# The 257th key of a cross attention taken out of the batch loop, and a shared expert's tiles dealt out five and three

## The chip, the cores and the metric

The kernel is one program on one core of a Trainium2 chip. Its time is device microseconds of one launch; three runs of the kernel before lie between 1725.35 and 1731.73 us, with a median of 1728.91 us. Engine names are those of the profile: PE is TensorE (matmuls; PEld its weight loads), DVE VectorE, ACT ScalarE, POOL GpSimd, SP the engine that issues most DMAs.

## The reference, cut to what matters

The program is a two-layer perceiver: x is 32 batches of 32 tokens, 1024 tokens by 512 features. Six stages follow each other, each adding to x: a cross attention to a context, a linear attention with an MLP, a self attention with a dense mixture of eight experts, a second cross attention, a second self attention, and a routed mixture (top 2 of 8) with a shared expert. The change is in the fourth stage and at the edges of the sixth.

Fourth stage (16 heads of 32, a context of 257 keys for each batch):

```
q = (LN(x) @ wq.T), k = (ctx @ wk.T), v = (ctx @ wv.T)      split into 16 heads of 32
scores = where(mask, q k^T / sqrt(32), -1e9)                32 queries x 257 keys, each head and batch
out = softmax(scores) @ v                                   back to 1024 x 512
x = x + out @ wo_w.T + wo_b
```

Sixth stage:

```
routed = sum over the two best experts e of weight[e] * (silu(x w1[e]) w2[e])
shared = sigmoid(x @ shared_gate_w) * ((silu(gate) * up) @ shared_down)
x = x + routed + shared
```

## The kernel before, in words

Tokens lie in T = 8 tiles of 128; features in C = 4 chunks of 128. Large products are done in three float32r passes: an operand is split into a high part (a cast on ACT) and a low part (a subtraction on DVE), and `split_product` (L837 to L839) adds high*high, high*low and low*high into one PSUM bank. Small products are plain float32 matmuls; the trace shows each of those as two records. Weights come as units of 128x2048 values (1 MB): SP loads them raw (`load_unit`), ACT makes the high part (`split_high`, `next_after`), DVE the low part (`split_low`).

The engines run lists of instructions written out by hand, each in its own order. What binds them is a plan (`plan()`), which gives every PE result ("job") its PSUM banks, the engine that drains it, and the number of the semaphore step at which it is ready. PE waits for a bank until the job before it in that bank is drained.

Fourth stage, per batch b of 32, with the work on batch b-1 woven in (PE's order in one turn of the loop):

- `k4`: keys of b, 4 x 4 x 3 passes of 256 columns; `v4` part 0: values of its first 128 keys, 12 passes of 512 columns
- `p4`: the probabilities of b-1 (256 keys) turned, 8 transposes (L1225); ACT copies them out (L1645)
- `l4`: the 257th column of the probabilities of b-1 turned to one row, 4 transposes (L1230); ACT copies it out (L1647)
- `v4` part 1: 12 passes; `s4`: scores of b, 16 matmuls on 32x32 pieces of the array with 257 columns (L1240)
- `o4`: output of b-1. For each of four groups of heads: 8 matmuls with 128 keys by 32 columns (L1256), then 4 with one key (L1258), all with 32 columns of queries.

DVE meanwhile copies values out of PSUM (L2274), masks the scores (L2279, L2281), takes the maximum (L2282, L2283), waits for ACT's four exponentials (L1653), and scales them by the reciprocal sum (L2287, L2288). That last step releases `p4` of the next turn. The keys and the values of the 257th key are made for all batches at once before and in the first turn (`kl`, `vl`); SP copies one row of these values (`VL[v]`) to a one-row buffer per batch (`vrow`, L789), after waiting for `o4` of two batches before, in the same queue that loads the next contexts and writes zeros to the scatter area.

After the loop, with unit 3.o (the output weight, already loaded) split at the last turn, `x4` multiplies each token tile by it (12 passes), DVE adds it to x and normalises, PE transposes (`turn`).

Sixth stage: tokens are scattered to expert order by indirect DMAs (POOL), and 23 tiles of 128 slots follow, each: transposes of the gathered tile (`xt`), product with w1 (`m1`), transposes of the hidden tile (`mt`), product with w2 (`m2`). The shared expert's last product (`os`, one token tile of 12 passes each, added to x by DVE's `weighted`, L2223) is done for four token tiles before the expert tiles, while scatter and expert weights arrive, and for four after them, while the last results are scattered. At the end DVE adds two gathered results to each token tile (L2438, 16 instructions), and SP stores it.

Of the kernel before, what the change touches and what calls it, by code (L numbers as in the profile page):

```python
# [17 lines left out]
P = 128  # L18
D = 512
# [16 lines left out]
NVR = 2  # L36
# [7 lines left out]
NXS, NHS, NYS = 3, 2, 3  # L44

# [17 lines left out]
       "row_of": (7 * P + E * E, PB), "pos": (7 * P + E * E + PB, 1)}  # L63
NCON = 7 * P + E * E + PB + 1


def constants():
# [12 lines left out]
    con[:, -1 - PB:-1] = (np.arange(P)[:, None] // SEQ) == np.arange(PB)  # L80
    con[:, -1] = np.arange(P) % SEQ
# [95 lines left out]
def plan():  # L177
# [119 lines left out]
    for b in range(BATCH + 1):  # L297
# [5 lines left out]
        if b >= 1:  # L303
            J.add(("p4", b - 1), "act", banks=2, at=4)
            J.add(("l4", b - 1), "act", at=6)
# [47 lines left out]
    for t in range(TG):  # L353
        J.add(("os", t), "dve", unit="5.down")
    J.add(("xt", 0), "dve", split=True)
# [9 lines left out]
    for t in range(TG, T):  # L365
        J.add(("os", t), "dve", unit="5.down.again")
# [3 lines left out]
def build(nc, x, ctx, ctx_t, ctx_last, mask, units, vecs, rows, scalars, small, small2, jbd, con, dis, meta, xs_dram, yt_dram, meta_dram, out):  # L370
    J = plan()

    with ExitStack() as stack:
# [61 lines left out]
        dec = sb("dec", [P, 8, R])  # L435
# [92 lines left out]
        vrow_in = [sem(f"vrow_in{i}") for i in range(NVR)]  # L528
# [103 lines left out]
        pl4 = sc[:, 1024:2048].rearrange("p (n d) -> p n d", n=2)  # L632
        vrow = XN
        Z = pool_area[:, 4 * 4096 - D:]
        assert o <= 4 * 4096 - D
# [49 lines left out]
        def _(sp):  # L685
            experts = units[EXPERT_ROW:EXPERT_ROW + 2 * E].rearrange("(e w) p c d -> e w p c d", w=2)

            def load_unit(u):
                if earlier(u, raw_slot) is not None:
                    sp.wait_ge(w_split, earlier(u, raw_slot) + 1)  # L690
                elif u >= TILE0:
                    sp.wait_ge(dve_drained, J.drain["su", G - 1, C - 1][1])
                if u < TILE0:
# [84 lines left out]
            for b in range(BATCH):  # L778
# [3 lines left out]
                if b == 1:  # L782
                    sp.wait_ge(act_drained, J.drain["vl",][1])
                    sp.wait_ge(ready, J.ready["t5", T - 1])
# [9 lines left out]
            v = BATCH - 1  # L794
            sp.wait_ge(ready, J.ready["o4", v - NVR])
            sp.dma_start(vrow[0:1, v % NVR, :], VL[v:v + 1, :]).then_inc(vrow_in[v % NVR], 16)
# [28 lines left out]
        def _(pe):  # L825
# [377 lines left out]
            for b in range(BATCH + 1):  # L1203
# [14 lines left out]
                if b >= 1:  # L1218
# [24 lines left out]
                if b >= 1:  # L1243
                    wait(("l4", v))
                    wait(("v4", v, 1))
                    pe.wait_ge(vrow_in[v % NVR], 16 * (v // NVR + 1))
                    wait_banks(("o4", v))
                    bk = banks(("o4", v))
                    for hb in range(C):
                        for k in range(KT + 1):  # L1250
                            for hl in range(HG):
# [7 lines left out]
                    mm.then_inc(ready, 1)  # L1259

# [3 lines left out]
            turn(lambda t: token_major(("x4", t), wo4, T1, t), "t7", lambda ms: feature_major(("q5",), wait_unit("4.q"), T1, 0, ms),  # L1264
# [92 lines left out]
            shared_out("5.down", range(TG))  # L1357
# [21 lines left out]
            transpose_in(0)  # L1379
            for i in range(NT + 1):  # L1380
# [11 lines left out]
            shared_out("5.down.again", range(TG, T))  # L1392

        @block.scalar
        def _(act):
# [232 lines left out]
            for b in range(BATCH + 1):  # L1628
# [11 lines left out]
                if b == BATCH:  # L1640
                    next_after("3.v")
# [858 lines left out]
```

## Time and profile before

| what | value |
|---|---|
| median of three runs | 1728.91 us |
| the profiled execution's own time | 1731.42 us |
| its span, first to last instruction | 1729.6 us |
| mean granted clock of PE | 0.967 of full speed |
| PE busy | 1623.1 us, 94% of the span, 16830 matmul records |
| DVE / ACT / POOL busy | 54% / 37% / 11% |
| chain that ended last, by engine | PE 81%, DVE 8%, issue 5%, ACT 3%, DMA 2% |

A timeline row gives the start, the length from first start to last end, the engine, line and operation, what is written from what, its shape, the number of records that were merged into the row, and in brackets the idle time before it with what ended it. Matmuls overlap: a record is longer than the step to the next one. The chain of waits is the view that shares out the time with no overlap.

### The profile page before, as it was taken

The numbers are of one execution on the slowest core, as the hardware profiler recorded it, in microseconds if no ns is written. First come the engines' busy times: TensorE is split into PE (matmuls) and PEld (weight loads), VectorE is DVE, ScalarE is ACT, GpSimd is POOL, SyncE is SP. The second block draws the span as 40 slices with busy tenths as digits, with TensorE's granted clock in tenths as the row PEclk, the third lists the DMA queues.
The fourth block names the chain that finished last, engine by engine and source line by source line (L and its number), as shares of the span: only waits on it lengthen the run. The fifth ranks groups of instructions, "written<-read, shape, count | busy, mean of one in ns | idle before, by whom it ended". The sixth has DMA issues, their size and how long they took to land.

```text
span 1729.6 us, 37845 instructions
## 1 busy us (share of the span) xinstructions
PE 1623.1 (94%) x16830; PEld 1308.5 (76%) x16830; DVE 940.7 (54%) x1369; ACT 645.9 (37%) x1138; POOL 193.3 (11%) x168
## 2 busy tenths in 40 slices
PE   6888799999999999999999999999979998989996
PEld 3634678888777788878888888888868776778885
DVE  5412775335457574463545555545545266568985
ACT  3211054334534311122344333343333412338982
POOL 1300520000000000040000000000004000083221
PEclk9999789999999999999999999999989998999998
DMA  5398001111010111111111111111020100089995
GB/s 218 140 353 308 1 25 55 49 49 56 25 52 28 49 47 48 46 57 39 49 56 57 57 57 45 49 51 38 26 80 25 55 4 28 2 300 362 409 407 188
DMA packets 60673, 172.57 MB, mean 100 GB/s; under 512 B 7280, under 2 KB 24192, under 8 KB 50016
## 3 DMA queue, kind: packets, MB, share of 16 engines
q1 hardware_dynamic: 53536, 153.86, 24.6%
q0 software_dynamic: 3664, 10.27, 1.5%
q10 hardware_dynamic: 3312, 6.03, 1.0%
q8 instruction: 133, 2.18, 0.5%
q14 instruction: 28, 0.23, 0.0%
HBM read 151.68 MB, written 18.39 MB: 98 GB/s over the span
## 4 chain that ended last, share of the span: by engine, by line
PE 81%; DVE 8%; issue 5%; ACT 3%; DMA 2%; POOL 1%; SPq 1%; DVEq 0%; ACTq 0%; POOLq 0%
PE PS L837 22%; PE PS L839 21%; PE PS L838 21%; PE PS L1256 2%; PE PS L1096 2%; PE PS L1225 2%; PE PS L1258 1%; PE PS L993 1%; PE PS L1240 1%; PE PS L1363 1%; PE PS L852 1%; PE PS L972 1%; DVE bns L1830 1%; PE PS L1110 1%; PE PS L1230 1%
## 5 line engine op out<-in xcount | busy, mean ns | idle before, releaser
L1761 POOL TENSOR_TENSOR rs<-ve,half 128x1 f32<-128x1 f32 (+1 forms) x64 | 46.7, 729 | 1337.5 <-DVE ve L1850 1020.3
L837 PE MATMUL PS<-T1h,Wh 128*128 128x512 f32 x480 | 191.7, 399 | 3.9 <-issue 3.9
L838 PE MATMUL PS<-T1l,Wh 128*128 128x512 f32 x480 | 190.1, 396 | 0.0
L839 PE MATMUL PS<-T1h,Wl 128*128 128x512 f32 x480 | 189.7, 395 | 0.0
L1902 DVE TENSOR_TENSOR Wl<-W,Wh 128x2048 fp32r<-128x2048 f32 x45 | 103.9, 2312 | 113.5 <-ACT Wh L1412 113.3
L837 PE MATMUL PS<-CTh,Wh 128*128 128x256 f32 x512 | 149.4, 292 | 2.4 <-ACT SCP L1626 2.4
L839 PE MATMUL PS<-CTh,Wl 128*128 128x256 f32 x512 | 146.0, 285 | 0.0
L838 PE MATMUL PS<-CTl,Wh 128*128 128x256 f32 x512 | 146.0, 285 | 0.0
L2274 DVE COPY pool_area<-PS 128x512 f32<-128x512 f32 x64 | 44.3, 692 | 170.6 <-PE PS L839 170.6
L837 PE MATMUL PS<-Wh,B1h 128*128 128x512 f32 x336 | 132.8, 395 | 0.0
L839 PE MATMUL PS<-Wh,B1l 128*128 128x512 f32 x336 | 131.0, 390 | 0.0
L838 PE MATMUL PS<-Wl,B1h 128*128 128x512 f32 x336 | 130.9, 389 | 0.0
L1412 ACT CAST Wh<-W 128x2048 fp32r<-128x2048 f32 x45 | 85.9, 1909 | 119.7 <-PE PS L839 110.9
L837 PEld LDWEIGHTS PS<-T1h,Wh 128*128 128x128 f32 x480 | 92.1, 192 | 23.0 <-issue 4.0
L839 PEld LDWEIGHTS PS<-T1h,Wl 128*128 128x128 f32 x480 | 92.0, 192 | 19.8
L838 PEld LDWEIGHTS PS<-T1l,Wh 128*128 128x128 f32 x480 | 92.1, 192 | 18.9
L837 PE MATMUL PS<-Wh,CTh 128*128 128x512 f32 x256 | 103.4, 404 | 0.0
L837 PEld LDWEIGHTS PS<-CTh,Wh 128*128 128x128 f32 x512 | 99.2, 194 | 4.1 <-issue 2.9
L839 PE MATMUL PS<-Wh,CTl 128*128 128x512 f32 x256 | 100.2, 391 | 0.0
L838 PE MATMUL PS<-Wl,CTh 128*128 128x512 f32 x256 | 100.1, 391 | 0.0
L838 PEld LDWEIGHTS PS<-CTl,Wh 128*128 128x128 f32 x512 | 99.4, 194 | 0.0
L839 PEld LDWEIGHTS PS<-CTh,Wl 128*128 128x128 f32 x512 | 99.3, 194 | 0.0
(352 smaller groups left out, 3473.9 us busy)
## 6 DMA issues: line engine op xcount, KB each, us to landing
W<-units_dram SPq DMA_DIRECT2D x54, 1024.0 KB, 4.9
pool_area<-units_dram SPq DMA_DIRECT2D x19, 1024.0 KB, 7.7
pool_area<-ctx_t_dram SPq DMA_DIRECT2D x32, 512.0 KB, 4.2
T1f<-ctx_dram SPq DMA_DIRECT2D x25, 512.0 KB, 7.3
SCP<-units_dram SPq DMA_DIRECT2D x9, 1024.0 KB, 7.8
H<-ctx_t_dram SPq DMA_DIRECT2D x15, 516.0 KB, 8.5
T1f<-ctx_t_dram SPq DMA_DIRECT2D x12, 516.0 KB, 8.0
xs_dram<-pool_area SPq DMA_DIRECT2D x23, 256.0 KB, 2.5
```

What stands on the lines that cost most here:

```text
L837: nc.tensor.matmul(out_, a[0], b[0], start=first, stop=False)
L838: nc.tensor.matmul(out_, a[0], b[1], start=False, stop=False)
L839: return nc.tensor.matmul(out_, a[1], b[0], start=False, stop=last)
L852: mm = nc.tensor.transpose(o_[:, c * P:(c + 1) * P], src(t)[:, c * P:(c + 1) * P], ident)
L972: mm = nc.tensor.matmul(banks(("s", t))[j * SEQ:(j + 1) * SEQ, 0:KEYS], QK[:, c, b * SEQ:(b + 1) * SEQ], CT[b % NCT][:, c, 0:KEYS], start= ...
L1096: mm = nc.tensor.matmul(bk[js, hl, hb * SEQ:(hb + 1) * SEQ], a_, k[hs, hb, ts], start=(i == 0), stop=(i == len(pairs) - 1))
L1225: mm = nc.tensor.transpose(bk[:, k, hl * P:(hl + 1) * P], S4[v % 2][:, hl, k * P:(k + 1) * P], ident)
L1256: nc.tensor.matmul(out_, Vb[v % 2][:, k, hs], PT4[v % 2][:, k, ps], start=(k == 0), stop=False)
L1412: nc.scalar.copy(high_w(u), raw(u)).then_inc(w_high, 1)
L1761: nc.gpsimd.tensor_tensor(rs[:, t, 0:n], ve[:, t, 0:n], half[:, 0:n], ALU.pow).then_inc(power_ready, 1)
L1902: nc.vector.tensor_tensor(low_w(u), raw(u), high_w(u).bitcast(F32), ALU.subtract).then_inc(w_split, 1)
L2274: nc.vector.tensor_copy(Vb[b % 2][:, k, :], banks(("v4", b, k))).then_inc(dve_drained, 1)
```

## The change: what it does

- **257th key.** In the loop, `l4` (transposes, ACT copy), the 16 one-key matmuls of `o4` and SP's 32 row copies are gone. `o4` waits for `p4` in place of `l4`. Instead, DVE keeps the scaled probability of the 257th key in `last_probs` (one instruction on 128x4 values per batch, ahead of the large scaling, which now covers 256 keys); every eighth batch it transposes these in 32x32 blocks and spreads them over the batches of their group by a constant mask (`last_key`, one product of 128x256 values).
- In the second turn PE transposes the last values (`vlt`, 4 transposes of 32x128), and DVE spreads them over heads (`values_turned`, 128x512 values).
- In the turn of b = 31, after `o4` of batch 30, PE multiplies these spread values with the raw output weight 3.o (`m4`, 4 results of 4 float32 matmuls, each 128x32 by 512 columns, in four column strips); ACT copies the four results after the exponentials of the last batch.
- Each `x4` tile gets one more float32 matmul, 128x128 by 512 columns: spread probabilities times `m4`.
- SP's load of unit 4.k, into the raw slot of 3.o, waits for the last `m4`. The split of unit 4.q comes after the last `o4` and its drain, on ACT and on DVE (before: ahead of them).
- **Shared expert.** `SHARED = 5`: three `os` tiles, then the transposes of the first gathered tile, then two more `os` tiles; three remain behind the expert tiles. ACT makes the first gathered tile's high part before the second expert unit's; DVE its low part before the second unit's, and adds the two later `os` tiles after that.

```diff
         if b >= 1:
             J.add(("p4", b - 1), "act", banks=2, at=4)
-            J.add(("l4", b - 1), "act", at=6)
+        if b == 1:
+            J.add(("vlt",), "dve", at=6)
...
+        if b == BATCH - 1:
+            for p in range(NPL):
+                J.add(("m4", p), "act", at=(0, 1, 3, 6)[p])
...
+                if earlier(u, raw_slot) == UNIT["3.o"]:
+                    sp.wait_ge(ready, J.ready["m4", NPL - 1])
...
-                if b >= 1:
-                    v = b - 1
-                    if v >= NVR:
-                        sp.wait_ge(ready, J.ready["o4", v - NVR])
-                    sp.dma_start(vrow[0:1, v % NVR, :], VL[v:v + 1, :]).then_inc(vrow_in[v % NVR], 16)
...
-                    wait_banks(("l4", v))
-                    bk = banks(("l4", v))
-                    for hl in range(HG):
-                        mm = nc.tensor.transpose(bk[0:1, hl * P:(hl + 1) * P], S4[v % 2][:, hl, KT * P:KEYS], ident)
...
-                                if k < KT:
-                                    nc.tensor.matmul(out_, Vb[v % 2][:, k, hs], PT4[v % 2][:, k, ps], start=(k == 0), stop=False)
-                                else:
-                                    mm = nc.tensor.matmul(out_, vrow[0:1, v % NVR, hs], pl4[0:1, v % 2, ps], start=False, stop=True)
+                                mm = nc.tensor.matmul(out_, Vb[v % 2][:, k, hs], PT4[v % 2][:, k, ps], start=(k == 0), stop=(k == KT - 1))
...
+                if b == BATCH - 1:
+                    u = UNIT["3.o"]
+                    pe.wait_ge(w_full[raw_slot(u)], 16 * fills(u))
+                    wait(("vlt",))
+                    for p in range(NPL):
+                        wait_banks(("m4", p))
+                        for hb in range(C):
+                            mm = nc.tensor.matmul(banks(("m4", p))[hb * SEQ:(hb + 1) * SEQ, :], VLT[:, hb, p * NBL:(p + 1) * NBL, :],
+                                                  raw(u)[:, hb, :], start=True, stop=True)
+                        mm.then_inc(ready, 1)
...
+            def context_out(t):
+
+                p, cols = t * PB // NBL, slice(t * P % (NBL * SEQ), t * P % (NBL * SEQ) + P)
+                wait_banks(("x4", t))
+                for c in range(C):
+                    split_product(banks(("x4", t)), cut(T1, slice(None), c, tok(t)), cut(wo4, slice(None), c, slice(None)), c == 0, False)
+                wait(("m4", p))
+                pe.wait_ge(last_ready, p + 1)
+                nc.tensor.matmul(banks(("x4", t)), last_spread[:, p, cols], M4[:, p, :], start=False, stop=True).then_inc(ready, 1)
...
-            shared_out("5.down", range(TG))
+            shared_out("5.down", range(SHARED - 2))
...
             transpose_in(0)
+            shared_out("5.down", range(SHARED - 2, SHARED))
...
-            shared_out("5.down.again", range(TG, T))
+            shared_out("5.down.again", range(SHARED, T))
...
+                if b == BATCH - 1:
+                    for p in range(NPL):
+                        act.wait_ge(ready, J.ready["m4", p])
+                        nc.scalar.copy(M4[:, p, :], banks(("m4", p))).then_inc(act_drained, 1)
+            next_after("3.v")
...
+            def last_key(p):
+
+                fence()
+                link(nc.vector.transpose(last_turned, last_probs.rearrange("p b l -> p (b l)")))
+                nc.vector.tensor_tensor(last_spread[:, p, :].rearrange("p (b q) -> p b q", b=NBL), bc(last_turned.unsqueeze(1), P, NBL, SEQ),
+                                        bc(con_("batch_of").unsqueeze(2), P, NBL, SEQ), ALU.mult).then_inc(last_ready, 1)
...
-                nc.vector.tensor_tensor(S, S, bc(tiny[:, 1, 8:8 + C].unsqueeze(2), P, C, KEYS), ALU.mult).then_inc(prob_ready, 1)
-            next_after("3.v")
-            o4_drain(BATCH - 1)
+                step(nc.vector.tensor_tensor(last_probs[:, b % NBL, :], S[:, :, KT * P], tiny[:, 1, 8:8 + C], ALU.mult))
+                S_keys = S[:, :, 0:KT * P]
+                nc.vector.tensor_tensor(S_keys, S_keys, bc(tiny[:, 1, 8:8 + C].unsqueeze(2), P, C, KT * P), ALU.mult).then_inc(prob_ready, 1)
+                if b % NBL == NBL - 1:
+                    last_key(b // NBL)
+            o4_drain(BATCH - 1)
+            next_after("3.v")
...
             split_low(TILE0)
-            for t in range(2):
-                weighted(("os", t), t, E)
-            split_low(TILE0 + 1)
-            for t in range(2, TG):
+            for t in range(SHARED - 2):
                 weighted(("os", t), t, E)
             low_tile(("xt", 0), (XTh, XTl), 0)
+            split_low(TILE0 + 1)
+            for t in range(SHARED - 2, SHARED):
+                weighted(("os", t), t, E)
```

## Rows read from the trace of the kernel before

**Rows 1.** Timeline, PE, one turn of the loop; columns as said above

```profile
1040.63 1.03 PE L1225 MATMUL PS<-cst,pool_area 128*128 128x128 f32 x8
...
1045.45 0.35 PE L1256 MATMUL PS<-pool_area 128*32 128x32 f32 x16
...
1045.92 0.33 PE L1256 MATMUL PS<-pool_area 128*32 128x32 f32 x16
1046.18 0.26 PE L1258 MATMUL PS<-SCP,XN 1*32 1x32 f32 x8
...
1047.29 0.38 PE L837 MATMUL PS<-CTh,Wh 128*128 128x256 f32 x1
...
1055.89 1.03 PE L1225 MATMUL PS<-cst,pool_area 128*128 128x128 f32 x8
```

**Rows 2.** Chain of waits, same turn: start, share of the chain in us, what

```profile
1041.66 0.44 PE PS L1230 x4
...
1045.80 0.19 PE PS L1258 x8
```

**Rows 3.** One line's instructions, L1256: ns min/median/max, first and last start

```profile
L1256 PE MATMUL PS<-pool_area x2048: 196/196/262, 816.4 to 1289.9; 128*32 128x32 f32 x187
```

**Rows 4.** Stretches: length, busy of PE, PEld, DVE, ACT, POOL; clock; DMA

```profile
796.00:1276.40 480.40, 480.36 (x6633) 410.92 (x6631) 248.88 (x311) 183.29 (x434) 0.00 (x0) 1.00 0.16 50
...
1291.20:1296.70 5.50, 5.50 (x13) 4.34 (x14) 0.00 (x0) 0.00 (x0) 0.00 (x0) 0.50 0.00 0
```

**Rows 5.** Timeline, DVE, the same turn as rows 1

```profile
1049.49 0.17 DVE L2283 TENSOR_SCALAR tiny<-tiny 128x4 f32<-128x4 f32 x1
...
1052.02 1.23 DVE L2288 TENSOR_TENSOR pool_area<-pool_area,tiny 128x1028 f32<-128x1028 f32 x1
```

**Rows 6.** Timeline, PE, the end of the loop

```profile
1276.10 0.26 PE L1258 MATMUL PS<-SCP,XN 1*32 1x32 f32 x8
1284.31 1.97 PE L1225 MATMUL PS<-cst,pool_area 128*128 128x128 f32 x8 [7.95 <-DVE pool_area L2288]
...
1287.84 0.44 PE L1256 MATMUL PS<-pool_area 128*32 128x32 f32 x16 [0.71 <-ACT SCP L1647]
...
1291.20 0.77 PE L837 MATMUL PS<-Wh,T1h 128*128 128x512 f32 x1 [0.76 <-issue]
```

**Rows 7.** Timeline, ACT, the end of the loop

```profile
1286.31 1.01 ACT L1645 COPY pool_area<-PS 128x1024 f32<-128x1024 f32 x1 [1.75 <-PE PS L1225]
```

**Rows 8.** Timeline, PE, float32 matmuls of 512 columns in two other stages

```profile
122.72 1.94 PE L993 MATMUL PS<-T1f,pool_area 128*32 128x512 f32 x12 [1.43 <-ACT pool_area L1519]
...
1363.00 7.03 PE L1272 MATMUL PS<-pool_area,jb 128*128 128x512 f32 x16
```

**Rows 9.** Timeline, PE, start of the expert tiles

```profile
1550.45 0.79 PE L837 MATMUL PS<-Wh,XTh 128*128 128x512 f32 x1 [4.65 <-DVE XTl L1915]
...
1557.97 0.50 PE L837 MATMUL PS<-W6h,XTh 128*128 128x512 f32 x1 [0.69 <-DVE XTl L1915]
```

**Rows 10.** Timeline, DVE, start of the expert tiles

```profile
1546.19 2.29 DVE L1902 TENSOR_TENSOR W6l<-pool_area,W6h 128x2048 fp32r<-128x2048 f32 x1 [3.45 <-ACT W6h L1412]
1548.40 1.40 DVE L2223 SCALAR_TENSOR_TENSOR X<-PS,cw,X 128x512 f32<-128x512 f32 x2
1549.72 0.68 DVE L1915 TENSOR_TENSOR XTl<-PS,XTh 128x512 fp32r<-128x512 f32 x1
1550.31 2.28 DVE L1902 TENSOR_TENSOR W6l<-pool_area,W6h 128x2048 fp32r<-128x2048 f32 x1
```

**Rows 11.** Timeline, DVE, the end of the program

```profile
1711.88 0.75 DVE L2223 SCALAR_TENSOR_TENSOR X<-PS,cw,X 128x512 f32<-128x512 f32 x1 [1.97 <-PE PS L839]
1714.60 0.75 DVE L2223 SCALAR_TENSOR_TENSOR X<-PS,cw,X 128x512 f32<-128x512 f32 x1 [1.97 <-PE PS L839]
1715.46 0.75 DVE L2438 SCALAR_TENSOR_TENSOR X<-H,tiny,X 128x512 f32<-128x512 f32 x1
```

**Rows 12.** DMA issues at 1707.3 to 1707.8 us: size, us to landing

```profile
pool_area<-yt_dram SPq DMA_DIRECT2D x1, 512.0 KB, 4.9
```

More of the change, by code:

```diff
@@ L35 @@
 NC4 = 2
-NVR = 2
+NBL = 8
+NPL = BATCH // NBL
 NR = 2
@@ L79, in constants @@
     con[:, 7 * P:7 * P + E * E] = (f < e).astype(np.float32).reshape(1, -1)
-    con[:, -1 - PB:-1] = (np.arange(P)[:, None] // SEQ) == np.arange(PB)
-    con[:, -1] = np.arange(P) % SEQ
+    rows = np.arange(P)[:, None]
+    for name, value in (("row_of", rows // SEQ == np.arange(PB)), ("pos", rows % SEQ), ("batch_of", rows % SEQ // HG == np.arange(NBL))):
+        a, n = CON[name]
+        con[:, a:a + n] = value
     return con
@@ L352, in plan @@
         features(("su",), "dve", "5.up", g, True)
-    for t in range(TG):
+    for t in range(SHARED):
+        if t == SHARED - 2:
+            J.add(("xt", 0), "dve", split=True)
         J.add(("os", t), "dve", unit="5.down")
-    J.add(("xt", 0), "dve", split=True)
     for i in range(NT + 1):
@@ L364, in plan @@
             J.add(("mt", i), "dve", split=True)
-    for t in range(TG, T):
+    for t in range(SHARED, T):
         J.add(("os", t), "dve", unit="5.down.again")
@@ L527, in build @@
         ownlast = sem("ownlast")
-        vrow_in = [sem(f"vrow_in{i}") for i in range(NVR)]
+        last_ready = sem("last_ready")
         stored = sem("stored")
@@ L1226, in _ @@
                     mm.then_inc(ready, 1)
-                    wait_banks(("l4", v))
-                    bk = banks(("l4", v))
-                    for hl in range(HG):
-                        mm = nc.tensor.transpose(bk[0:1, hl * P:(hl + 1) * P], S4[v % 2][:, hl, KT * P:KEYS], ident)
+                if b == 1:
+                    wait(("vl",))
+                    wait_banks(("vlt",))
+                    bk = banks(("vlt",))
+                    for hb in range(C):
+                        mm = nc.tensor.transpose(bk[:, hb * BATCH:(hb + 1) * BATCH], VL[0:BATCH, hb * P:(hb + 1) * P], ident[0:BATCH, 0:BATCH])
                     mm.then_inc(ready, 1)
@@ L1243, in _ @@
                 if b >= 1:
-                    wait(("l4", v))
+                    wait(("p4", v))
                     wait(("v4", v, 1))
-                    pe.wait_ge(vrow_in[v % NVR], 16 * (v // NVR + 1))
                     wait_banks(("o4", v))
@@ L1249, in _ @@
                     for hb in range(C):
-                        for k in range(KT + 1):
+                        for k in range(KT):
                             for hl in range(HG):
@@ L1645, in _ @@
                     nc.scalar.copy(PT4[v % 2], banks(("p4", v), 2)).then_inc(act_drained, 1)
-                    act.wait_ge(ready, J.ready["l4", v])
-                    nc.scalar.copy(pl4[0:1, v % 2, :], banks(("l4", v))[0:1, :]).then_inc(act_drained, 1)
                     act.wait_ge(ready, J.ready["o4", v])
@@ L1726, in _ @@
                 load_tile(i)
-            for k in range(2):
-                split_high(TILE0 + k)
+            split_high(TILE0)
             def high_tile(key, dst, i):
@@ L1735, in _ @@
             load_tile(NXS)
-            for k in range(2, NW6):
+            for k in range(1, NW6):
                 split_high(TILE0 + k)
@@ L2264, in o4_drain, with values_turned @@
                                         T1h[:, :, qs].bitcast(F32), ALU.subtract).then_inc(dve_drained, 1)
+            def values_turned():
+                dve.wait_ge(ready, J.ready["vlt",])
+                src = banks(("vlt",))[:, 0:C * BATCH].rearrange("p (c b) -> p c b", c=C)
+                nc.vector.tensor_tensor(VLT, bc(src.unsqueeze(3), P, C, BATCH, HG),
+                                        bc(con_("row_of").unsqueeze(1).unsqueeze(1), P, C, BATCH, HG), ALU.mult).then_inc(dve_drained, 1)
+            def last_key(p):
[3 more added lines that the diff above has]
+                                        bc(con_("batch_of").unsqueeze(2), P, NBL, SEQ), ALU.mult).then_inc(last_ready, 1)
             low_context(0)
@@ L2428, in _ @@
                     split_low(TILE0 + 2 * i + 4)
-            for t in range(TG, T):
+            for t in range(SHARED, T):
                 weighted(("os", t), t, E)
```

29 lines of the change are left out of this document (15 added, 14 removed).

## The prediction

> **What bounds the kernel now.** I read the page first (parts 1, 2 and 4): PE is busy 94% of the span and holds 81% of the chain, so an edit counts by what it takes from or adds to PE's own line of work, or to the few places where PE stands still. Then, by stage, the stretches: in the fourth stage's loop PE is busy 480.36 of 480.40 us at full clock [rows 4]. The reader is to see that nothing else counts there: DVE is half idle, ACT more so. One turn takes 1055.89 - 1040.63 = 15.26 us [rows 1]. The timeline and the chain of one turn tell what the 257th key costs PE. PE's waits show the two holes that the change touches: 7.95 us at the end of the loop, before the last probabilities [rows 6], and 4.65 us before the first expert tile [rows 9].
>
> **The loop.** `l4` holds 0.44 us of the chain per turn [rows 2]. `o4` takes 1047.29 - 1045.45 = 1.84 us [rows 1]. A group of 16 records with 128 keys is 0.33 us long, of which the last record itself is 0.196 [rows 1, 3]: its 16 starts lie within 0.13. The one-key group begins 0.26 after the first of them [rows 1], so 0.13 passes in which nothing starts. Counted over a turn: four groups of 0.13, four one-key groups of 0.26 - 0.19 = 0.07 and eight such gaps of 0.13 (seven between groups, one to the next product) make 1.84, which is what the rows show. So the one-key products cost more than their 4 x 0.19 in the chain [rows 2]: each also makes a gap on its other side. Without them the four groups join: 0.15 for the first (0.35 long [rows 1]), 3 x 0.13, three joints of about 0.03 (an estimate: a few steps inside a group) and one gap, 0.77 in all. That saves 1.07, and with `l4` 1.51 per turn. Two bounds: 0.76 + 0.44 = 1.20 if the gaps stay, 1.6 if the joints cost nothing and the groups close up. I take 1.51, since the gaps stand only where the shape changes. The Trainium skill (TensorEngine Tiling (Array Packing), Tiling Modes, Key Properties) says that a change of tiling mode, not of the tile alone, drains TensorE. One key uses 32 of the rows, 128 keys use all, so by that rule seven of the eight gaps go; by the chain's shares alone they would stay. The timeline agrees with the rule. `o4` of 31 batches runs in such turns: 31 x 1.51 = 46.8 us.
>
> What could take the place of PE there: the scaled probabilities. L2288 ends at 1053.25, `p4` starts at 1055.89 [rows 1, 5], 2.64 us to spare. In the new turn `p4` comes 1.07 sooner after the scores, and one more DVE instruction on 128x4 values stands in the chain; the nearest row has 0.17 [rows 5], I take 0.2. 1.4 us are left. `last_key` stands behind the scaling, where DVE waits next for values that PE still has to make. SP loses 32 copies and the waits on `o4` before them, so contexts and zeros go out earlier; neither was waited for.
>
> **The last batch.** Here PE waits for the softmax, so the chain is DVE's and ACT's. It gains 0.2 (the same small instruction). `p4` of batch 31 is copied by 1287.32 [rows 7], while `o4` starts at 1287.84 behind the copy of the one row [rows 6]: -0.5. `o4` itself runs at half clock (the stretch after it has 0.50, the lower of TensorE's two levels, 1.2 GHz [rows 4]); I take -1.4, between 1.07 and twice that. Sum -1.7.
>
> **`m4`** falls into the hole before: 7.95, and 1.07 + 0.2 more, 9.2 us. A full float32 product of 512 columns takes 7.03 / 8 = 0.88 [rows 8]. If the four strips run side by side, 4 x 0.88 = 3.5 and all is hidden; if none does, 14.1, and 4.9 us stand out. The nearest row, with the same shape on four strips, has 12 records in 1.94 us where one after another would be 5.3 [rows 8]: I take 0. ACT's four copies stand where the split of 4.q stood, before `p4` is ready. That split now follows the last `o4` on ACT and DVE (2.29 there [rows 10]) and lies beside the first `x4` tile, which took over 5 us at half clock [rows 4]; 4.q is wanted only after `x4`. SP's load of 4.k waits some 3 us more; behind it stand a bias row and 4.v, for later stages.
>
> **`x4`** gets eight float32 products on PE's line, which nothing covers: 8 x 0.88 = +7.0. If the first one still runs at half clock, +7.9; less than 7.0 has no reason. **`vlt`**: four transposes of 32 columns, between 0 and the 0.44 of `l4`; I take +0.2.
>
> **The shared expert.** PE ends the first gathered tile's transposes at 1550.45 - 4.65 = 1545.80 [rows 9]; one tile of `os` is 1714.60 - 1711.88 = 2.72 [rows 11]. With five tiles in front PE would begin the first expert product at about 1548.5 without a wait: DVE makes that tile's low part before the second weight's split (1546.19 [rows 10]), which waits for its DMA. Next comes DVE's own order: that split ends at 1548.4, two `os` additions 1.4, two splits of 2.2, the second tile's low part 0.68 [rows 10]: 1554.9. The second expert product starts there, not at 1557.97 [rows 9]: -3.1, one tile of `os` further. At the end one tile less: -2.7, so L2438 could start at 1712.7 in place of 1715.46 [rows 11]; the first gathered pair lands then (issued by 1707.8, 4.9 later [rows 12]), so all of it counts, with nothing to spare. Sum -5.8; at least -2.7 (weights late in front), at most -6.5.
>
> **Sum.** -46.8 - 1.7 + 0 + 7.0 + 0.2 - 5.8 = -47.1. The profiled execution had 1731.4 (span 1729.6 and 1.8 around it): 1684.3. It lies 2.5 above the median of the three runs; against the median 1728.9 - 47.1 = 1681.8, say 1682.
>
> **Rivals.**
> - *The gaps stay*: what passes between groups is the time in which PE's queue brings up the next small products, not a change of shape. Then only the chain's shares go: 31 x 1.20 = 37.2, and 1691.5. For it: the first group of a turn is wider than the others [rows 1]. Against: 16 records start within 0.13 everywhere, and the gaps lie exactly at the changes.
> - *A rate per record*: `o4` takes time by its count of records, wherever they stand: 1.84 / 96 = 19 ns each, so 64 take 1.23, a turn saves 0.61 + 0.44 = 1.05, the loop 32.6, and 1696. Rows 1 and 3 speak against it: 9 ns from start to start inside a group. The Trainium skill (TensorE: Matmul & The Clock Gate, section "Wait — 56ns, not 53.3ns?") goes further and gives a floor of about 25 ns from start to start however few the columns; as an estimate from that page the loop would then save only some 17 us.
> - *The clock holds*: before, `x4` began with 5.5 us at half clock [rows 4] after the hole. `m4` fills a part of it. If PE stays at full clock, the last `p4` (1.97 long [rows 6]) loses 0.9, `o4` 0.3 and `x4` 2.7: 1678. Against: some 5 us of the hole remain, and small products follow.
> - *The front of the sixth stage gains nothing*, weights being late: 1685.
> - *Slower*: PE waits in every turn for L2288. The strided read of one column could make `last_probs` long, or `last_key` push it. From 1.4 us more in DVE's chain it takes over; at 1.4 + 1.5 the loop has lost its gain; the other terms sum to about 0, so slower by over 0.5% needs 3.2 us per turn, 1738 and more. Against: no DVE instruction on four values in the trace is near that [rows 5].
>
> **How the numbers follow.** Forecast 0.70 (its own range 1677 to 1688), gaps stay 0.14, clock holds 0.08, front gains nothing 0.04, a rate per record 0.02, slower 0.02. The range of 8 in 10 must take in the gaps' case with its own spread of 3 us upward, and the holding clock downward, with 4 us of spread between runs: 1674 to 1695. 0.5% of the time is 8.6 us, about what can be told from no change; all but the last case are faster by more: 0.97, 0.01, 0.02.
>
> **What would show it.** After: a turn of 13.75 us from `p4` to `p4` (14.06 if the gaps stay, 14.2 at a rate per record), PE still without idle time in the loop; `o4` at 0.77 in place of 1.84; 32 records of `m4` products inside the hole, which shrinks to some 5 us; `x4` rows with two float32 records of 0.43 each per tile; no idle time before the first expert product and one of some 3 us before the second; three `os` tiles behind. I am wrong if PE shows waits on L2288 in the loop, if `m4` ends after the last probabilities are there, or if DVE's last sixteen additions wait for the gathered pairs.

## The result, and the profile after

The changed kernel takes 1685.16 us (median of four runs, 1681.05 to 1692.88) beside 1729.6 for the kernel before: 0.976 of it, 95% interval 0.9729 to 0.9792. Forecast was 1682 with 1674 to 1695. Two further series of it, run later, gave 0.9735 (0.9714 to 0.9756) and 0.9756 (0.9738 to 0.9774). The profiled execution is the lowest of its four runs, 1681.05 with a span of 1679.3, so 50.3 of span lie between the two profiles and 44.4 between the medians; what follows keeps the two apart.

The page after, parts 1 and 4. PE's share stays, its busy time falls by 47.2 us from 1623.1, and it has 1100 records fewer:

```profile
PE 1575.9 (94%) x15730; PEld 1268.6 (76%) x15730; DVE 945.2 (56%) x1410; ACT 629.5 (37%) x1110; POOL 197.3 (12%) x168
...
PE 81%; DVE 8%; issue 5%; ACT 2%; DMA 2%; POOL 1%; SPq 1%; POOLq 0%; DVEq 0%; ACTq 0%
```

The timeline of PE after, one turn (the long products of 512 and 256 columns are left out):

```profile
1041.60 1.03 PE L1229 MATMUL PS<-cst,pool_area 128*128 128x128 f32 x8
...
1045.31 0.71 PE L1246 MATMUL PS<-pool_area 32*32 32x257 f32 x32
1045.96 0.78 PE L1260 MATMUL PS<-pool_area 128*32 128x32 f32 x64
1046.67 0.38 PE L841 MATMUL PS<-CTh,Wh 128*128 128x256 f32 x1
...
1055.27 1.04 PE L1229 MATMUL PS<-cst,pool_area 128*128 128x128 f32 x8
```

The turn is 1055.27 - 1041.60 = 13.67 us where it was 15.26 [rows 1]. The four groups of 16 records and the four one-key groups between them have become a single row of 64 records, 0.78 from first start to last end: no gap as long as those of [rows 1] stands inside it.

The end of the loop, PE and then DVE:

```profile
1223.63 0.78 PE L1260 MATMUL PS<-pool_area 128*32 128x32 f32 x64
1224.26 3.98 PE L1269 MATMUL PS<-W,XN 128*32 128x512 f32 x32
1233.56 1.97 PE L1229 MATMUL PS<-cst,pool_area 128*128 128x128 f32 x8 [5.31 <-DVE pool_area L2330]
1236.62 1.08 PE L1260 MATMUL PS<-pool_area 128*32 128x32 f32 x64 [1.10 <-ACT pool_area L1666]
1238.47 0.76 PE L841 MATMUL PS<-Wh,T1h 128*128 128x512 f32 x1 [0.76 <-issue]
...
1243.20 1.02 PE L1284 MATMUL PS<-H,pool_area 128*128 128x512 f32 x2
```

```profile
1223.70 2.28 DVE L1926 TENSOR_TENSOR Wl<-W,Wh 128x2048 fp32r<-128x2048 f32 x1
1225.90 1.22 DVE L2319 TENSOR_TENSOR pool_area<-PS,mk 128x1028 f32<-128x1028 f32 x1
...
1232.20 0.16 DVE L2328 TENSOR_TENSOR pool_area<-pool_area,tiny 128x4 f32<-128x4 f32 x1
1232.29 1.22 DVE L2330 TENSOR_TENSOR pool_area<-pool_area,tiny 128x1024 f32<-128x1024 f32 x1
1233.42 0.20 DVE L2300 STREAM_TRANSPOSE pool_area<-pool_area 128x32 f32<-128x32 f32 x1
1233.66 0.43 DVE L2301 TENSOR_TENSOR pool_area<-pool_area,cst 128x256 f32<-128x256 f32 x1
```

The 32 records of `m4` (L1269) lie in what was a wait of 7.95 [rows 6]; 5.31 are left. The same instruction of DVE ends the wait, with the new small one (L2328) in front of it and `last_key` (L2300, L2301) behind. Before all of that stands a 2.28 us split of the output weight: the wait for the last probabilities is DVE's work from that split on, with ACT's exponentials (a wait of 1.95) in its middle. The fourth result of `m4` starts 0.34 late, for a bank that the scores hold until DVE has masked them (L2319): without that the row is 3.64 long, as the run with the moved split further down shows.

The start of the expert tiles, PE, and the last additions, DVE:

```profile
1507.59 0.66 PE L1385 MATMUL PS<-cst,pool_area 128*128 128x128 f32 x4 [0.25 <-ACT pool_area L1765]
...
1510.02 0.50 PE L841 MATMUL PS<-W6h,XTh 128*128 128x512 f32 x1 [1.78 <-DVE XTl L1939]
```

```profile
1663.91 0.75 DVE L2247 SCALAR_TENSOR_TENSOR X<-PS,cw,X 128x512 f32<-128x512 f32 x1 [1.97 <-PE PS L843]
1664.77 0.75 DVE L2482 SCALAR_TENSOR_TENSOR X<-H,tiny,X 128x512 f32<-128x512 f32 x1
...
1670.91 0.75 DVE L2482 SCALAR_TENSOR_TENSOR X<-H,tiny,X 128x512 f32<-128x512 f32 x1 [0.26 <-DMA pool_area<-yt_dram]
```

The wait of 4.65 before the first expert product [rows 9] is gone, one of 1.78 before the second is there, and the last additions wait once, 0.26, for a gathered pair.

Where the 50.3 between the profiles come from, by windows with the same two instructions at their ends. Columns as in [rows 4]. First before: the output tiles (from the first `x4` product to the next stage's first float32 product, L1272), the fifth stage up to the first `os`, from there to the last expert tile's `m1`, and on to the first final addition. Then the same four after:

```profile
1291.20:1363.00 71.80, 71.80 (x321) 59.27 (x321) 28.27 (x50) 26.89 (x40) 18.21 (x16) 0.96 0.09 30
1363.00:1534.32 171.32, 157.41 (x3570) 124.78 (x3568) 96.55 (x179) 44.20 (x62) 22.19 (x25) 0.93 0.14 45
1534.32:1693.04 158.72, 153.32 (x745) 125.45 (x744) 134.72 (x97) 130.67 (x134) 60.87 (x37) 0.98 0.95 378
1693.04:1715.46 22.42, 20.07 (x91) 16.08 (x89) 8.42 (x9) 4.99 (x7) 3.88 (x3) 1.00 0.40 142
```

```profile
1238.47:1316.49 78.02, 78.02 (x337) 61.79 (x337) 30.64 (x51) 28.26 (x41) 18.36 (x16) 0.97 0.11 41
1316.49:1489.92 173.43, 158.97 (x3569) 126.04 (x3568) 96.50 (x179) 43.92 (x62) 22.20 (x25) 0.91 0.13 45
1489.92:1645.07 155.15, 153.12 (x757) 125.75 (x756) 135.46 (x98) 130.57 (x134) 64.64 (x37) 1.00 0.97 386
1645.07:1664.77 19.70, 17.35 (x79) 13.83 (x77) 7.67 (x8) 4.99 (x7) 3.87 (x3) 1.00 0.32 109
```

| stretch | before | after | difference |
|---|---|---|---|
| start to the first `p4` (not touched) | 811.6 | 808.7 | -2.9 |
| first `p4` to the first `x4` product | 479.6 | 429.8 | -49.8 |
| output tiles | 71.8 | 78.0 | +6.2 |
| fifth stage (not touched) | 171.3 | 173.4 | +2.1 |
| first `os` to the last `m1` | 158.7 | 155.2 | -3.6 |
| last `m1` to the first final addition | 22.4 | 19.7 | -2.7 |
| final additions to the end | 14.1 | 14.5 | +0.4 |

Two of the differences are not the change's by any edit, -2.9 and +2.1. In both stretches the granted clock moves from execution to execution: over all profiles of this case the first takes 808.7 to 815.6 at clocks of 0.96 to 0.97, the fifth stage 168.0 (clock 0.95) to 175.8 (clock 0.90), whatever kernel. The third window shows the same trap: before, its clock is 0.98, after, 1.00.

### The profile page after: what moved, and what is told of

Same layout as the page of the kernel before. It is cut to its first block, busy times and chain, and to the rows that moved or that the text cites. A ratio compares the mean times of both kernels' runs of the same rounds, so it can differ in the third digit from the quotient of the medians.

```text
span 1679.3 us, 35604 instructions
## 1 busy us (share of the span) xinstructions
PE 1575.9 (94%) x15730; PEld 1268.6 (76%) x15730; DVE 945.2 (56%) x1410; ACT 629.5 (37%) x1110; POOL 197.3 (12%) x168
## 4 chain that ended last, share of the span: by engine, by line
PE 81%; DVE 8%; issue 5%; ACT 2%; DMA 2%; POOL 1%; SPq 1%; POOLq 0%; DVEq 0%; ACTq 0%
PE PS L841 23%; PE PS L842 22%; PE PS L843 22%; PE PS L1100 2%; PE PS L1229 2%; PE PS L997 1%; PE PS L976 1%; PE PS L1260 1%; PE PS L1246 1%; PE PS L1385 1%; PE PS L856 1%; DVE bns L1854 1%; PE PS L1114 1%; ACT SCP L1473 1%; DVE Wl L1926 1%
## 5 line engine op out<-in xcount | busy, mean ns | idle before, releaser
L1672 ACT ACTIVATE pool_area<-pool_area,tiny 128x257 f32<-128x257 f32 x128 | 63.7, 499 | 109.8 <-DVE tiny L2323 109.8
```

The source lines that it names most:

```text
L1672: ins = nc.scalar.activation(S4[b % 2][:, hb, :], S4[b % 2][:, hb, :], ACT.Exp, bias=tiny[:, 7 + b % 2, hb:hb + 1], accum_out=tiny[:, 9 + ...
```

## The experiments

The twelve runs fall into four series. The runs of a series, and the kernel before beside them, share a chip; each ratio is to that kernel before.

**The two parts alone.** The changed kernel with four shared tiles in front and four behind, and the kernel before with five and three (the same lines the other way; ACT's and DVE's order go with them):

```diff
-            shared_out("5.down", range(SHARED - 2))
+            shared_out("5.down", range(TG))
...
             transpose_in(0)
-            shared_out("5.down", range(SHARED - 2, SHARED))
...
-            shared_out("5.down.again", range(SHARED, T))
+            shared_out("5.down.again", range(TG, T))
```

> The changed kernel with the shared expert's tiles back at four in front and four behind; the 257th key stays out of the loop. Theory (the parts add up): the stage with the key keeps its gain, so the turn stays at 13.67 us and the end of the loop as in the changed kernel, while the way from the first shared tile to the second expert product goes back from 20.1 to 23.65 us and the way from the last shared product to the first final addition from 9.2 to 11.94. That is 3.55 + 2.7 = 6.25 us more than the changed kernel: with 1685 there, about 1691, a ratio to before of 0.978. Rival (the front gains nothing because something later, weights or scatter, evens it out): 2.7 more only, 1688. Rival (the five-three split is worth nothing at all): 1685.

> The kernel before with only the shared expert's tiles dealt out five and three. Theory: -3.55 in front of the second expert product and -2.7 at the end, 6.2 in all: 1729.6 - 6.2 = 1723.4, ratio 0.9964. In the profile the second expert product starts 20.1 us after the first shared tile, not 23.65, and the first final addition comes 9.2 us after the last shared tiles begin to be worked off, not 11.9. Rival (the gathered pairs bound the end): only the 3.55, 1726, ratio 0.998. Rival (nothing): 1729.6.

The key alone: 1689.66, ratio 0.9778 (0.9764 to 0.9791), that is -38.4 us, the ratio's share of 1729. The tiles alone: 1724.75, 0.9981 (0.9970 to 0.9992), -3.3 us likewise and half of the 6.2 expected. Together 41.7, beside 41.5 for the changed kernel by its ratio of 0.976 (44.4 by the medians). The turn is 13.67 in the first and 15.27 in the second, so the parts don't disturb each other. The tiles' 0.9981 is also the number of the second run's rival, that the gathered pairs bound the end, but not for its reason: the windows show a gain at the end and hardly one in front. Windows from the first `os` to the last `m1`, and from there to the first final addition, of the key alone and then of the tiles alone:

```profile
1493.06:1649.53 156.47, 152.23 (x746) 124.71 (x744) 134.69 (x97) 130.56 (x134) 58.52 (x36) 0.99 0.96 381
1649.53:1671.95 22.42, 20.08 (x91) 16.10 (x89) 8.42 (x8) 4.99 (x7) 3.88 (x3) 1.00 0.41 143
```

```profile
1534.34:1689.50 155.16, 153.13 (x757) 125.87 (x756) 135.50 (x98) 130.71 (x134) 62.91 (x36) 1.00 0.96 385
1689.50:1709.35 19.85, 17.36 (x79) 13.84 (x77) 7.67 (x8) 4.99 (x7) 3.86 (x3) 1.00 0.33 111
```

The end is as expected, 22.42 against 19.85. The front is not: four tiles take 156.5 here, not 158.7. Over all profiles with four in front it is 158.7, 156.5, 156.9 and 156.9; with five, leaving out the two kernels at the end of this section, which change DVE's order there, 155.15, 155.16, 155.15, 155.9, 156.9, 157.7 and 158.4. The medians are 156.9 and 155.9: the front gains about 1, not 3.

**What the one-key products cost.** Two edits of the kernel before. One fills 127 more rows with zeros, so that the product has the shape of its neighbours; the other leaves it one row high and puts all sixteen behind the others:

```diff
-mm = nc.tensor.matmul(out_, vrow[0:1, v % NVR, hs], pl4[0:1, v % 2, ps], start=False, stop=True)
+mm = nc.tensor.matmul(out_, vrow[:, v % NVR, hs], pl4[:, v % 2, ps], start=False, stop=True)
```

> The kernel before, with its one-key products made over 128 rows, the other 127 holding zeros: the same 96 records per turn in the same order and the same transposes of the 257th column, but each product has the shape of its neighbours, 128x32 by 32 columns. Theory (the change of shape costs, not the record): the gaps of 0.13 and the 0.07 go, and the 96 records take 1.5 times the 0.78 us that 64 take in the changed kernel, 1.17 in place of 1.84. A turn goes from 15.27 to 14.6, the loop saves 31 x 0.67 = 21 us: 1709, ratio 0.988. Rival (a rate per record, 19 ns each wherever it stands): 1.84 as before, 1729.6, ratio 1.00. Rival (128 rows take longer to load than one): a turn above 15.27, over 1730.

```diff
-for hb in range(C):
-    for k in range(KT + 1):
+for ks in (range(KT), range(KT, KT + 1)):
+    for hb, k in itertools.product(range(C), ks):
         for hl in range(HG):
...
```

> The kernel before with the one-key products as they are (one row, 16 matmuls, 32 records), but all of them behind the 32 products with 128 keys, not four behind each group of eight: the same 96 records per turn with two changes of shape (into the one-key products and out of them) in place of eight. Theory (a change of shape costs some 0.12 us, a record 10 to 12 ns): o4 takes 0.6 for the 64 records, one gap, 0.2 to 0.3 for the 32 small ones and one gap to the next product, 1.1 in place of 1.84. The turn goes from 15.27 to about 14.5, 31 x 0.74 = 23 us: 1707, ratio 0.987. Rival (a one-key record is slow by itself, 0.26 for each eight): 0.6 + 4 x 0.26 + gap = 1.75, under 3 us, 1727.

Padded: 1698.49, 0.9838 (0.9821 to 0.9855), a larger gain than expected. In its profile 25.7 lie between the first and the last `p4` (446.95 in place of 472.68), 1.6 behind that, and 2.6 in the output tiles (69.2 in place of 71.8), whose clock was 1.00 in this execution and 0.96 before. With the one-key products behind the others: 1705.28, 0.9875 (0.9857 to 0.9894), where 0.987 was expected. The timeline of PE, first and last rows of `o4` in the padded kernel with the products on both sides of it (here L1257 has 128 keys and L1259 the padded one), then the other kernel:

```profile
1014.81 0.72 PE L1241 MATMUL PS<-pool_area 32*32 32x257 f32 x32
1015.46 0.34 PE L1257 MATMUL PS<-pool_area 128*32 128x32 f32 x15
1015.61 0.21 PE L1259 MATMUL PS<-SCP,XN 128*32 128x32 f32 x2
...
1016.24 0.26 PE L1259 MATMUL PS<-SCP,XN 128*32 128x32 f32 x7
1016.43 0.38 PE L838 MATMUL PS<-CTh,Wh 128*128 128x256 f32 x1
```

```profile
1019.05 0.78 PE L1256 MATMUL PS<-pool_area 128*32 128x32 f32 x64
1019.76 0.45 PE L1258 MATMUL PS<-SCP,XN 1*32 1x32 f32 x32
1020.14 0.38 PE L837 MATMUL PS<-CTh,Wh 128*128 128x256 f32 x1
```

From the first of them to the next product, the same 96 records take 1016.43 - 1015.46 = 0.97 where all have one shape, 1.09 with the one-key products behind and 1.84 with them between [rows 1]. The step to that next product, 128x128, is itself a change of shape (it takes 0.19 from the last one-key group, as long as from the others to the next group [rows 1]), so these are one, two and eight changes. From one to two is 0.12, from two to eight 0.75: 0.12 us for each change both times. Turns are 14.40, 14.52 and 15.27, so `o4` accounts for all of it. The record itself takes 8 ns: the padded kernel's 96 need 0.26 more than the changed kernel's 64 (0.97 and 0.71), both with one change. A rate per record is refuted, and so is a slow one-key record: 32 of them take 0.38 with the change behind them, 8 ns each without it.

**What stands on PE's line and what in its wait.** The output tiles without their float32 products, which leaves the 257th key out of the output, and `m4` made twice:

```diff
-                    split_product(banks(("x4", t)), cut(T1, slice(None), c, tok(t)), cut(wo4, slice(None), c, slice(None)), c == 0, False)
...
-                nc.tensor.matmul(banks(("x4", t)), last_spread[:, p, cols], M4[:, p, :], start=False, stop=True).then_inc(ready, 1)
+                    mm = split_product(banks(("x4", t)), cut(T1, slice(None), c, tok(t)), cut(wo4, slice(None), c, slice(None)), c == 0, c == C - 1)
+                mm.then_inc(ready, 1)
...
-                        for hb in range(C):
+                        for hb in (*range(C), *range(C)):
                             mm = nc.tensor.matmul(banks(("m4", p))
```

> The changed kernel without the eight float32 products of the output tiles, so the 257th key's part of the output is left out. Theory (they stand on PE's own line and nothing covers them): each tile takes 2.72 in place of 3.62 us, and the way from the first output tile to the next stage's first product goes from 78.0 to about 71.5: 6.2 to 7.0 us less, 1685 - 6.6 = 1678.4, ratio 0.9705. Rival (DVE's normalisation sets the pace of the tiles, PE's products lie beside it): under 3 us, 1682 or more.

> The changed kernel with the 16 products of m4 made twice over (the second time over the first, same values). Theory (they are hidden: PE waits for the last probabilities anyway): m4 takes 7.2 to 8 us in place of 4.0, PE's wait for the last probabilities shrinks from 5.3 to 1.3, and the time stays at that of the changed kernel within 0.5 us. The last p4 may then run at full clock: it and the half-clock stretch after it give back up to 4 us (the clock follows what PE did just before). Rival (no longer hidden, because ACT's copies of m4 come late and push p4's copy): +2 to +4 us between the last turns and the first output tile.

Without the products: 1676.08, 0.9704 (0.9691 to 0.9718). Its window of output tiles, and that of the changed kernel in the last series:

```profile
1239.11:1311.05 71.94, 71.94 (x321) 59.46 (x322) 30.64 (x51) 28.26 (x41) 18.36 (x16) 0.96 0.13 45
```

```profile
1240.14:1319.08 78.94, 78.94 (x336) 62.29 (x337) 30.64 (x51) 28.28 (x41) 18.36 (x16) 0.96 0.11 41
```

At an equal clock of 0.96 the eight products cost 7.0 us. PE is busy throughout, so nothing of DVE's normalisation shows. With `m4` twice: 1684.32, 0.9726 (0.9706 to 0.9746), beside 0.9735 for the changed kernel on that chip. PE's timeline with the doubled products:

```profile
1226.21 7.07 PE L1269 MATMUL PS<-W,XN 128*32 128x512 f32 x64
1235.52 1.56 PE L1229 MATMUL PS<-cst,pool_area 128*128 128x128 f32 x8 [2.23 <-DVE pool_area L2330]
```

The row is 3.1 us longer and the wait 3.1 us shorter: `m4` is free as long as the wait lasts. `p4` behind it takes 1.56 in place of 1.97: the clock over it is 0.65 here and 0.50 in the changed kernel.

**A sixth tile in front.**

```diff
-SHARED = 5
+SHARED = 6
```

> The changed kernel with six shared tiles in front of the expert tiles and two behind. In front PE now waits 1.78 us for the second tile's low part, so a sixth tile of 2.72 costs 0.95 there. Theory (at the end the gathered pairs land just in time with five): one tile less behind gains nothing, since the first final addition cannot start before its pair lands, DVE waits about 2.5 us for it; +0.9 in all, 0 to +1.5. Rival (PE still bounds the end): -2.7 there, -1.8 in all, and no wait on the pairs. From the profile: time from the second to the last expert product, and from the last expert product to the first final addition (19.7 in the changed kernel; 17.0 by the rival, 19.2 to 19.7 by the theory).

1689.37, 0.9748 (0.9729 to 0.9767), 3.7 more than the changed kernel on that chip. DVE at the end, and PE's waits from the first `os` on (line waited for, us in total, times, longest):

```profile
1670.50 0.75 DVE L2247 SCALAR_TENSOR_TENSOR X<-PS,cw,X 128x512 f32<-128x512 f32 x1 [1.97 <-PE PS L843]
1673.92 0.75 DVE L2482 SCALAR_TENSOR_TENSOR X<-H,tiny,X 128x512 f32<-128x512 f32 x1 [2.67 <-DMA pool_area<-yt_dram]
```

```profile
PE PS L841 <- DVE XTl L1939: 1.8, 1, 1.8
PE PS L841 <- DVE HTl L1939: 1.5, 1, 1.5
```

DVE waits 2.67 for the pair and only 0.16 of the moved tile's 2.72 is gained (19.54 from the last `m1` in place of 19.70): with five, the pairs were just in time. In front the expectation was wrong: the wait of 1.8 stays and the whole tile is paid. The edit puts the sixth tile ahead of the first gathered tile's transposes, and what ends that wait is a chain that starts there (ACT's cast, ACT's and DVE's split of the second unit, two additions, two splits, the second tile's low part). It moved by the same 2.72.

**The split on the chain, and a version with all of it.** First DVE's split of the output weight behind the last scaling:

```diff
-                if b == BATCH - 1:
-                    next_after("3.k")
                 dve.wait_ge(ready, J.ready["s4", b])
...
+                if b == BATCH - 1:
+                    next_after("3.k")
                 if b % NBL == NBL - 1:
```

> The changed kernel with one instruction moved: DVE's low part of the output weight (2.28 us) stands behind the scaling of the last batch's probabilities, not in front of that batch's masking. Theory (what PE waits for at the end of the loop is DVE's chain, and this split lies on it): the last probabilities come 2.2 us sooner, PE's wait of 5.3 us shrinks to about 3.1, the split is done by the time PE has made p4 and o4 of the last batch; -2.2 us, about 1683 beside 1685, and perhaps less half clock behind the shorter wait. Rival (the chain is the scores' and ACT's, the split lies beside it): wait still 5.3, same time. Rival (the split is now late for the first output tile): PE waits for it there, 0 to +1.

> The changed kernel once more on the same chip, as the measure for the three others of this call: 0.976 of the kernel before, between 0.973 and 0.979; a turn of 13.67 us.

1683.10, 0.9730 (0.9704 to 0.9755), beside 1685.71 and 0.9735: the time can't tell them apart. The profile can:

```profile
1232.62 1.97 PE L1229 MATMUL PS<-cst,pool_area 128*128 128x128 f32 x8 [3.66 <-DVE pool_area L2328]
```

The wait is 3.66 in place of 5.31 and the row of `m4` 3.64 in place of 3.98, and from the last but one `p4` to the last it takes 12.29 in place of 14.29. Then two more edits to it, and last the doubled `m4` as well:

```diff
-M4 = Hf[:, 0:NPL * D].rearrange("p (n d) -> p n d", n=NPL)
+M4 = nc.alloc_sbuf_tensor_at("M4", [P, NPL, D], F32R, offset=h_at)
-last_spread = area(last_at, NPL, NBL * SEQ)
+last_spread = nc.alloc_sbuf_tensor_at("last_spread", [P, NPL, NBL * SEQ], F32R, offset=area_at + 4 * last_at)
...
-            for k in range(2, NW6):
-                split_low(TILE0 + k)
+            split_low(TILE0 + 2)
...
                     low_tile(("mt", i), (HTh, HTl), i)
+                    if i == 0:
+                        split_low(TILE0 + 3)
```

> The changed kernel with three edits in three stretches. (a) The low part of the output weight behind the last scaling, as in the run before: -1.9 at the end of the loop. (b) The eight float32 products of the output tiles as float32r in one pass (both operands cast where they are written anyway): 0.23 in place of 0.87 each, so 78.0 to 72.9 us from the first output tile to the next stage's first product, -5.1; if a change of type between products costs something as a change of shape does, up to 8 x 0.25 less of it. (c) In front of the expert tiles DVE splits the fourth unit after the second gathered and the first hidden tile, not before: the wait of 1.8 us before the second expert product goes, -1.8; rival: the late split then holds up the fourth product and it is given back by the 22nd tile. Sum -8.8: 1676 to 1677 beside 1685, ratio 0.9685. If only (b) counts: 1680.

> The run before (low part behind the scaling, one float32r pass for the 257th key in the output tiles, the fourth unit's split later) with the products of m4 made twice over, to fill what is left of PE's wait. Theory (the clock follows what PE did just before): the wait of 3.7 us for the last probabilities goes to about 0.3, the last p4 and o4 of the loop and the first output tile run less at half clock, -1 us: 1678.5 where the run before had 1679.65 and the changed kernel 1685, ratio 0.9710. Rival (m4's second half now pushes ACT's copies and with them p4): +1 to +2.

> The changed kernel once more, beside the run with all edits on the same chip: 1685, ratio 0.975, so that the other is faster by 6 to 7 us. From the first shared tile to the last expert product 155.2 us where no stretch at half clock falls into it, up to 158 where one does.

The first: 1679.65, 0.9718 (0.9703 to 0.9733), where 1676 to 1677 was expected. Its window of output tiles, then one of its `x4` tiles' last products:

```profile
1243.59:1316.67 73.08, 73.08 (x328) 60.34 (x329) 30.65 (x51) 28.28 (x41) 18.38 (x16) 0.97 0.15 55
```

```profile
1248.44 0.40 PE L1284 MATMUL PS<-M,last_spread 128*128 128x512 f32 x1
```

One record of float32r in place of two of float32 gives back 4.9 of 5.1 expected. Edit (c) gave 0.35, not 1.8: the second expert product starts 19.75 after the first `os` in place of 20.10, because PE then waits 1.1 for ACT ahead of it. With `m4` twice: 1672.17 us, 0.9683 (0.9658 to 0.9707), beside 1685.37 and 0.9756 (0.9738 to 0.9774) for the changed kernel on the same chip. This version is faster than the kernel before and than the changed one, whose interval lies apart from its own. The end of its loop:

```profile
1231.24 7.07 PE L1269 MATMUL PS<-W,XN 128*32 128x512 f32 x64
1238.55 1.09 PE L1229 MATMUL PS<-cst,pool_area 128*128 128x128 f32 x8 [0.23 <-DVE pool_area L2328]
1240.74 0.76 PE L1260 MATMUL PS<-pool_area 128*32 128x32 f32 x64 [1.10 <-ACT pool_area L1666]
```

PE hardly stands still ahead of `p4`, and `p4` and `o4` now run at the higher clock (1.09 and 0.76 where the changed kernel has 1.97 and 1.08; the clock over them is 1.00 in place of 0.50). The output tiles still begin at the lower one (0.54 from 1242.23 to 1245.60). The first output product comes 3.7 after `p4`, not 4.9. The 13.2 between the medians is more than the 6 to 7 expected: the profiles show 2.0 for the split, 1.2 behind `p4` and 78.94 - 72.61 = 6.3 in the output tiles, 9.5 in all. Where the rest comes from is open, since the profiled execution (1680.37) is the slowest of the five, of which three lie between 1670.48 and 1672.17. Against the changed kernel's profile in this series (1684.93) it loses 5.3 up to the first `p4`, which no edit touches: 815.5 at clock 0.96 beside 810.2 at 0.97. The three fast executions had mean clocks of 0.973 to 0.976, the two others 0.966 and 0.967.

## Why the prediction was right, and where its sizes were off

The likeliest case came true, its mechanisms did but for the front of the sixth stage, and 1685 lies 3 above the forecast. That the sum fits so well is in part luck: from the first `p4` to the first `x4` product the change gained 1.5 more than forecast (49.8 beside 48.3), at the sixth stage 2.4 less. By its steps:

- *The loop*, 1.51 per turn: it is 15.27 - 13.67 = 1.60, the upper bound. `o4` takes 1046.67 - 1045.96 = 0.71, where 0.77 was worked out: the joints between groups (0.03 each) hardly exist. That is 1.13 of the 1.60; the rest, 0.47, went with `l4` (0.44). From the first `p4` to the last it is 472.68 - 424.84 = 47.8, close to 46.8, but otherwise made up: 30 turns of 1.60 are 48.0, `vlt` takes 0.55 of it back in its turn (0.2 was taken, 0.44 the bound), and the turn before the last `p4` gives only 0.4, since PE waits at its end. To count 31 turns was a slip of about 1.1.
- *Why the gaps go*: a change of shape costs 0.12 us, as the padded and the reordered products show, and the record 8 ns. The Trainium skill (TensorEngine Tiling (Array Packing), Tiling Modes, Key Properties) says that a change of tiling mode drains TensorE; these runs agree, and give the price. The floor of about 25 ns from start to start that the Trainium skill names elsewhere (TensorE: Matmul & The Clock Gate, section "Wait — 56ns, not 53.3ns?") is not seen where four column strips take turns: the 96 records of the padded kernel began within 0.97, 10 ns apart on the mean. Both rivals that rest on the records, gaps that stay and a rate per record, are refuted by runs, not only by the changed kernel's total.
- *The probabilities keep up*: PE waits on L2330 once, after the last turn. No such wait stands in the loop. `last_probs` takes 0.16 (0.2 taken) and `last_key` 0.2 + 0.43, behind the scaling.
- *The last batch*, -1.7: the two terms behind the last `p4` were -0.5 and -1.4; from there to the first `x4` product 6.90 became 4.91, -2.0.
- *`m4`* at nothing: shown by doubling it. Without the wait for a bank it takes 3.64 (3.5 worked out): the four strips do run side by side.
- *`x4`*, +7.0: 7.0 at equal clocks, 6.2 between the two profiles.
- *The clock holds* was a rival with 0.08; the changed kernel still drops, as the 1.97 of its last `p4` shows. With the wait filled it came true for `p4` and `o4` and helped; the first output tile began at the lower clock even then.
- *The front of the sixth stage*, -3.1: this term failed in size. The second expert product was put at 1554.9, that is 20.6 after the first `os`; it came after 20.1. What was wrong was the other end of the difference, the 1557.97 of the profile before [rows 9]. There PE waits longest for the first product (4.65; 3.5 to 4.1 in the three other profiles with four tiles in front) and takes longest from the first product to the second (7.5 at the lower clock; 6.2 to 6.5). The others reach the second product after 21.4 to 21.9, not 23.65. So the gain is 1 to 1.5. The wait before the first product went as forecast, and one of 1.78 stands before the second, where some 3 was said. The rival with no gain in front lies nearer than its 0.04 said.
- *The back*, -2.7: -2.7, and 0.35 of it given back in the additions, 0.26 by the wait on a pair. "Nothing to spare" was so; that such a wait stands there at all is what the prediction had named as a sign against it.

With the sizes of all runs the sum is -49.8 + 7.0 - 1.0 - 2.4 = -46.2, beside -44.4 between the medians and -41.7 for the two parts. The one thing not accounted for is the fifth stage: the four profiles of kernels without the new loop have 171.0 to 173.9 there, the ten with it 168.0 to 175.8. PE waits for another engine four times there, 0.8, 1.3, 1.3 and 0.5, before and after alike, so no new wait for a unit or a drain has come in; what differs is the clock and idle time for which the profile shows no releaser. If the change costs a microsecond or two there, by the clock's course after other waits, these runs don't settle it.

## What to carry to other kernels

Count the changes of shape among small matmuls, not the matmuls: to sort the one-row products behind those of 128 rows, or to pad them with zeros to their shape, brought 23 and 31 us by the medians with a few lines (26 of the 31 in the loop), where the whole change brought 44. Where work is put into a wait, double it to see whether it is free, and look for what on the other engine makes the wait. And take a difference at the edge of a wait from more than one profile: here the profile before showed 3.6 for an edit worth about 1.

## What the runs showed of the hardware that had not been expected

- Small float32 products of one shape in alternating column strips pass at 8 ns a record (96 in 0.97 us and 64 in 0.71, each with one change of shape behind); a one-row record is as quick (32 in 0.38 us, with the change behind).
- A change between 128x32 and 1x32 products costs PE 0.12 us at the higher clock, either way: 16 records of 128 rows and the change behind take 0.26, 8 of one row and the change 0.19 [rows 1].
- 64 float32 records of 128x32 by 512 in four strips took 7.07 us, each record 0.59 long: 0.11 a record.
- Filling most of a wait with useless products quickened what came after it: with 0.23 us of the wait left in place of 3.66, `p4` took 1.09 us, not 1.97 (clock 1.00, not 0.50).
